# One-hots compared four tiles at a time, layers skipped in the first pass, first table loaded first

## The diff under test

`OH_PARTS` has three parts instead of two, and the host lays the row numbers out block by block, so that one part of a block is one contiguous piece. The first staging load is issued ahead of the first row numbers. PE skips layers 1 to 3 in the first pass by four branches on the loop's register; the memsets of their inputs are gone, and the counts of the semaphores are lowered by one. DVE makes four one-hot tiles with one `tensor_tensor` whose two operands are both broadcast, instead of four `tensor_scalar`.

```diff
-OH_PARTS = [(0, 5), (5, N_OH)]
+OH_PARTS = [(0, 2), (2, 5), (5, N_OH)]
...
             def load_ids(i, n):
                 t0, t1 = OH_PARTS[i]
-                src = ids_onehot[t0:t1, bass.ds(n * BLOCK, BLOCK)].partition_broadcast(P)
-                sp.dma_start(ids_b[:, t0:t1, :], src).then_inc(ids_ready[i], 16)
+                src = ids_onehot[bass.ds(n * (N_OH * BLOCK) + t0 * BLOCK, (t1 - t0) * BLOCK)].partition_broadcast(P)
+                sp.dma_start(ids_b[:, t0:t1, :].rearrange("p t b -> p (t b)"), src).then_inc(ids_ready[i], 16)
...
+            load_item(0)
             load_ids(0, 0)
-            load_item(0)
             load_item(1)
+            load_item(2)
             load_ids(1, 0)
-            load_item(2)
             load_item(3)
+            load_ids(2, 0)
...
-                layer1(n, 0)
+                with pe.If(n > 0):
+                    layer1(n, 0)
                 transpose_rows(n, 1, 0)
-                layer1(n, 1)
+                with pe.If(n > 0):
+                    layer1(n, 1)
                 interactions(n, 0)
                 transpose_rows(n, 1, 1)
-                layer2(n)
+                with pe.If(n > 0):
+                    layer2(n)
                 transpose_rows(n, 1, 2)
-                layer3(n)
+                with pe.If(n > 0):
+                    layer3(n)
...
-                    nc.vector.tensor_scalar(onehot[0:KROWS, at % OH_RING, :], ids_b[0:KROWS, t, :],
-                                            row_id[KTS[t]][0:KROWS, k:k + 1], None,
-                                            ALU.is_equal).then_inc(onehot_made, 1)
+                    if k % OH_CHUNK == 0:
+                        several = [KROWS, OH_CHUNK, BLOCK]
+                        here = at % OH_RING
+                        nc.vector.tensor_tensor(onehot[0:KROWS, here:here + OH_CHUNK, :],
+                                                ids_b[0:KROWS, t:t + 1, :].to_broadcast(several),
+                                                row_id[KTS[t]][0:KROWS, k:k + OH_CHUNK].unsqueeze(2).to_broadcast(several),
+                                                ALU.is_equal).then_inc(onehot_made, OH_CHUNK)
...
-            nc.vector.memset(xd_high[:, :].bitcast(F32), 0.0).then_inc(xd_high_ready, 1)
-            nc.vector.memset(xd_low[:, :].bitcast(F32), 0.0).then_inc(xd_low_ready, 1)
-            nc.vector.memset(zt_high[:, :, :].bitcast(F32), 0.0).then_inc(z_high_ready, 1)
-            nc.vector.memset(zt_low[:, :, :].bitcast(F32), 0.0).then_inc(z_low_ready, 1)
-            nc.vector.memset(h1_high[:, :, :].bitcast(F32), 0.0).then_inc(h1_high_ready, 2)
-            nc.vector.memset(h1_low[:, :, :].bitcast(F32), 0.0).then_inc(h1_low_ready, 2)
```

More of the change, by code:

```diff
@@ L154, in build @@
         rows_ready = [[sem(f"rows_ready{j}_{g}") for g in range(XB)] for j in range(2)]
-        ids_ready = [sem(f"ids_ready{i}") for i in range(2)]
+        ids_ready = [sem(f"ids_ready{i}") for i in range(len(OH_PARTS))]
         onehot_made = sem("onehot_made")
@@ L168, in build @@
         z_in = [sem(f"z_in{t}") for t in range(3)]
-        zt_ones = sem("zt_ones")
         z_high_ready = sem("z_high_ready")
@@ L277, in store_y @@
             def store_y(n):
-                sp.wait_ge(y_copied, n + 3)
+                sp.wait_ge(y_copied, n + 2)
                 sp.dma_start(y[:, bass.ds(n * BLOCK, BLOCK)], y_row).then_inc(y_out, 16)
             sp.dma_start(idx[:, 0:2, :], idx_rows[:, 0:2, :]).then_inc(idx_ready[0], 16)
+            load_item(0)
             load_ids(0, 0)
-            load_item(0)
             load_item(1)
+            load_item(2)
             load_ids(1, 0)
-            load_item(2)
             load_item(3)
+            load_ids(2, 0)
             sp.dma_start(idx[:, 2:SUBS, :], idx_rows[:, 2:SUBS, :]).then_inc(idx_ready[1], 16)
@@ L297, in _ @@
                 load_ids(part, 1)
-            sp.wait_ge(xd_low_ready, 2)
+            sp.wait_ge(xd_low_ready, 1)
             sp.wait_ge(xt_dense, 1)
             load_dense(1)
-            sp.wait_ge(zt_ones, 1)
             def steps(n, loads):
@@ L309, in steps @@
                         load_ids(part, n + 2)
-                    sp.wait_ge(xd_low_ready, n + 3)
+                    sp.wait_ge(xd_low_ready, n + 2)
                     sp.wait_ge(xt_dense, n + 2)
@@ L414, in layer1 @@
                     pe.wait_ge(split_low, len(ITEMS))
-                    pe.wait_ge(xd_high_ready, i + 1)
-                    pe.wait_ge(xd_low_ready, i + 1)
+                    pe.wait_ge(xd_high_ready, i)
+                    pe.wait_ge(xd_low_ready, i)
                 else:
-                    pe.wait_ge(y_copied, i + 1)
+                    pe.wait_ge(y_copied, i)
                 for m in range(2 * half, 2 * half + 2):
@@ L427, in layer1 @@
                         if m == 0 and t == 0:
-                            pe.wait_ge(z_high_ready, i + 1)
+                            pe.wait_ge(z_high_ready, i)
                             low_ready = (z_low_ready, i + 1)
@@ L526, in round_h1 @@
             def round_h1(n, i):
-                act.wait_ge(l1_done, n * 2 + (i + 3))
+                act.wait_ge(l1_done, n * 2 + (i + 1))
                 nc.scalar.activation(h1_high[:, 2 * i:2 * i + 2, :].rearrange("p t b -> p (t b)"),
@@ L531, in relu_h2 @@
             def relu_h2(n):
-                act.wait_ge(l2_done, n + 2)
+                act.wait_ge(l2_done, n + 1)
                 for m in range(2):
@@ L537, in copy_y @@
             def copy_y(n):
-                act.wait_ge(l3_done, n + 2)
+                act.wait_ge(l3_done, n + 1)
                 act.wait_ge(y_out, n * 16 + 16)
@@ L583, in _ @@
             rows_to_xt(0, 1, 0)
-            act.wait_ge(l1_done, 2)
             round_dense(0)
@@ L594, in _ @@
             act.wait_ge(z_low_ready, BLOCKS)
-            act.wait_ge(zt_ones, 1)
             read_products(act, (1,))
@@ L648, in dense_low @@
             def dense_low(n):
-                dve.wait_ge(xd_high_ready, n + 2)
+                dve.wait_ge(xd_high_ready, n + 1)
                 nc.vector.tensor_tensor(xd_low[:, :], xd_raw[:, :], xd_high[:, :].bitcast(F32),
@@ L653, in z_low @@
             def z_low(n):
-                dve.wait_ge(z_high_ready, n + 2)
+                dve.wait_ge(z_high_ready, n + 1)
                 nc.vector.tensor_tensor(zt_low[:, :, :], zt[:, :, :], zt_high[:, :, :].bitcast(F32),
@@ L684, in _ @@
                 nc.vector.memset(bank_c[i][:, :], 0.0).then_inc(g_evac, 1)
-            nc.vector.memset(xd_high[:, :].bitcast(F32), 0.0).then_inc(xd_high_ready, 1)
-            nc.vector.memset(xd_low[:, :].bitcast(F32), 0.0).then_inc(xd_low_ready, 1)
-            nc.vector.memset(zt_high[:, :, :].bitcast(F32), 0.0).then_inc(z_high_ready, 1)
-            nc.vector.memset(zt_low[:, :, :].bitcast(F32), 0.0).then_inc(z_low_ready, 1)
-            nc.vector.memset(h1_high[:, :, :].bitcast(F32), 0.0).then_inc(h1_high_ready, 2)
-            nc.vector.memset(h1_low[:, :, :].bitcast(F32), 0.0).then_inc(h1_low_ready, 2)
+            dve.sem_inc(h1_high_ready, 2)
+            dve.sem_inc(h1_low_ready, 2)
             dve.sem_inc(h2_ready, 2)
-            dve.sem_inc(y_copied, 2)
+            dve.sem_inc(y_copied, 1)
             dve.sem_inc(y_out, 16)
@@ L704, in _ @@
             dve.wait_ge(split_low, len(ITEMS))
-            nc.vector.memset(zt_flat, 1.0).then_inc(zt_ones, 1)
+            nc.vector.memset(zt_flat, 1.0).then_inc(z_low_ready, 1)
             make_onehots(1, 0, AHEAD // 2)
@@ L737 @@
         "idx_rows": ids.reshape(SUBS, SUB, N_SPARSE).transpose(1, 0, 2)[:, :, [f - 1 for f in ROW_FEATS]],
-        "ids_onehot": ids.T[[f - 1 for f in ONEHOT_FEATS]],
+        "ids_onehot": ids.T[[f - 1 for f in ONEHOT_FEATS]].reshape(N_OH, BLOCKS, BLOCK).transpose(1, 0, 2).reshape(-1),
         "W1d": np.stack([W1[0:DIM], W1[DIM + PAIRS:]]),
```

## The computation

```python
e = jnp.stack([tbl_0[ids[:, 0]], ..., tbl_25[ids[:, 25]]], axis=1)      # 2048 x 26 x 128
combined = jnp.concatenate([dense[:, None, :], e], axis=1)              # 27 features
interactions = jnp.einsum('bfd,bgd->bfg', combined, combined)
z = jnp.concatenate([dense, interactions[:, iu, ju]], axis=1)           # 128 + 351
h = jnp.concatenate([z, dense], axis=1)                                 # 607
h = jnp.maximum(h @ W_top1 + b_top1, 0.0)                               # 512
h = jnp.maximum(h @ W_top2 + b_top2, 0.0)                               # 256
y = h @ W_top3
```

## The kernel as it stood

| what | value |
|---|---|
| median of 3 runs | 402.0 us (401.13 to 402.07) |
| the profiled execution's own time, its span | 401.84 us, 399.8 us |
| busy: PE, DVE, ACT, POOL | 332.1, 250.6, 109.1, 264.9 us |
| one-hot compares, line 629, DVE | 576 tiles in the list, 180.9 us busy |
| gathers, line 344, POOL | 272, 264.2 us busy, mean 971 ns, idle before them 88.5 us, 79.5 of it issue |
| POOL's waits for PE's transposes | 7.6 us in 10 waits |
| mean busy share of the DMA engines, 20 to 40 us | 1.05 |
| bytes by hardware queue, by POOL's queue | 27.02 MB, 17.84 MB |

### One profiled run, no edit

One profiled execution on the slowest core, in us unless ns is written; L12 is line 12 of the kernel. 1 busy time (PEld: TensorE's weight loads), 2 busy tenths in 40 slices (PEclk: granted clock), 3 DMA queues, 4 the chain that ended last, 5 costly groups with the idle time before them and its releaser, 6 DMA issues.

```text
span 399.8 us, 14714 instructions
## 1 busy us (share of the span) xinstructions
PE 332.1 (83%) x6204; PEld 306.2 (77%) x6204; DVE 250.6 (63%) x679; ACT 109.1 (27%) x230; POOL 264.9 (66%) x279
## 2 busy tenths in 40 slices
PE   0267738669998999899989998999899989999157
PEld 0266628559997999799979997899789978997155
DVE  4469972328936893779367937793779386933101
ACT  1234341012432233223422342225222422242011
POOL 6777787575777777777777777777777777730000
PEclk9999978698999999999999999999999999999659
DMA  6999779224454457544444486438543554310300
GB/s 62 236 235 241 196 129 119 76 57 146 91 102 119 154 88 93 126 152 96 99 121 150 94 93 130 146 93 98 124 145 96 102 125 142 90 26 0 111 15 0
DMA packets 36230, 45.14 MB, mean 113 GB/s; under 512 B 18189, under 2 KB 29077, under 8 KB 36218
## 3 DMA queue, kind: packets, MB, share of 16 engines
q1 hardware_dynamic: 26974, 27.02, 33.8%
q0 software_dynamic: 8704, 17.84, 16.8%
q10 hardware_dynamic: 540, 0.13, 0.1%
HBM read 37.88 MB, written 7.09 MB: 112 GB/s over the span
## 4 chain that ended last, share of the span: by engine, by line
PE 75%; DMA 8%; DVE 7%; issue 4%; ACT 3%; SPq 2%; ACTq 0%
PE bank_oh L397 17%; PE bank_oh L398 15%; PE bank_c L380 13%; PE bank_m L409 7%; DMA stage<-tbl_dram 7%; PE bank_m L405 7%; PE bank_x L362 7%; PE bank_m L406 7%; DVE onehot L629 3%; PE bank_m L455 2%; DVE tab_low L613 2%; DVE XT L645 1%; SPq L227 1%; ACT stage L534 1%; DMA prods_dram<-stage 1%
## 5 line engine op out<-in xcount | busy, mean ns | idle before, releaser
L344 POOL DMA_INDIRECT rows<-tbl_dram,idx x272 | 264.2, 971 | 88.5 <-issue 79.5
L629 DVE TENSOR_SCALAR onehot<-ids_b,row_id 125x256 fp32r<-125x256 int32 x576 | 180.9, 389 | 13.7 <-DMA ids_b<-ids_onehot_dram 9.1
L397 PE MATMUL bank_oh<-onehot,tab_high 125*128 125x256 f32 x576 | 153.1, 302 | 29.0 <-DVE tab_low L613 17.1
L398 PE MATMUL bank_oh<-onehot,tab_low 125*128 125x256 f32 x576 | 146.3, 290 | 0.0
L397 PEld LDWEIGHTS bank_oh<-onehot,tab_high 125*128 125x128 f32 x576 | 113.8, 198 | 36.1 <-issue 21.0
L398 PEld LDWEIGHTS bank_oh<-onehot,tab_low 125*128 125x128 f32 x576 | 114.4, 199 | 0.0
L380 PE MATMUL bank_c<-XT 128*27 128x27 f32 x4096 | 52.3, 194 | 16.1 <-issue 6.5
L380 PEld LDWEIGHTS bank_c<-XT 128*27 128x27 f32 x4096 | 44.5, 104 | 25.2 <-issue 21.6
L500 ACT COPY XT<-bank_oh 128x256 f32<-128x256 f32 (+1 forms) x80 | 31.5, 482 | 92.1 <-PE bank_oh L398 92.1
L508 ACT COPY XT<-bank_x 128x512 f32<-128x512 f32 (+1 forms) x64 | 39.9, 624 | 23.4 <-PE bank_x L362 23.4
L639 DVE COPY stage<-bank_c 128x432 f32<-128x432 f32 x32 | 19.2, 604 | 40.1 <-PE bank_c L380 32.6
(11 more groups left out here) (42 smaller groups left out, 223.9 us busy)
## 6 DMA issues: line engine op xcount, KB each, us to landing
prods_dram<-stage SPq DMA_DIRECT2D x8, 864.0 KB
ids_b<-ids_onehot_dram SPq DMA_DIRECT2D x8, 640.0 KB, 10.6
rows<-tbl_dram,idx POOLq DMA_INDIRECT x272
ids_b<-ids_onehot_dram SPq DMA_DIRECT2D x8, 512.0 KB
stage<-tbl_dram SPq DMA_DIRECT2D x9, 448.0 KB
stage<-prods_dram SPq DMA_DIRECT2D x60, 31.5 KB
xd_raw<-dense_t_dram SPq DMA_DIRECT2D x8, 128.0 KB
stage<-prods_dram SPq DMA_DIRECT2D x32, 28.0 KB
```

The lines of the kernel that those rows point to most:

```text
L344: nc.gpsimd.indirect_dma_start(out=rows[:, j, at, :], out_offset=None, in_=tables[ROW_FEATS[at] - 1], in_offset=bass.IndirectOffsetOnAxis( ...
L397: nc.tensor.matmul(out, tab_high[0:KROWS, at, :], moving, start=(k == 0), stop=False)
L398: last = nc.tensor.matmul(out, tab_low[0:KROWS, at, :], moving, start=False, stop=(k == KTS[t] - 1))
L629: nc.vector.tensor_scalar(onehot[0:KROWS, at % OH_RING, :], ids_b[0:KROWS, t, :], row_id[KTS[t]][0:KROWS, k:k + 1], None, ALU.is_equal).th ...
```

## On the chip

The kernel now needs 11.2% more time.

The changed kernel took 446.2 us (median of 4 runs, 445.37 to 449.97) against 402.03 (401.13 to 402.07): ratio 1.112, 95% interval 1.106 to 1.119. It is 44 us slower.

The account below looks back on a forecast made before the run. POOL instead of PE was to set the end: a floor of 347 us + 32 of held-up gathers = 379, and 36 of tail make 415, put at 412 us since a part of the blocks will lose less. Range 391 to 438 us.

Parts of the forecast that it names:

- PE sets the end before, and POOL runs close behind with a floor of 347 us: Loop of the kernel before: PE waits for almost nothing; POOL, a gather every 1.25 us, has a floor of about 347 us.
- Skipped layers and the new load order take the kernel to 388 us if PE alone counts: First pass: skipping layers 1 to 3 saves some 13 us, load order 2 to 4; PE alone would end near 388.
- The 2 to 3 us set aside for the branches: PE's loop: eight passes of four branches may take back 2 or 3 us of the gain.
- DVE hardly gains, 1.2 us for four tiles against 1.28: One-hot compares on DVE: four tiles take 1.2 us in the changed kernel against 1.28 before.
- Isolated compares cost a gather 0.5 us each; in the long runs gather and compare take turns, 4 us per block: Lookups: two-operand compares hold up POOL's gathers, some 0.5 us each if isolated; 4 us per block, 32 us in all.
- POOL's end plus 36 us: End of the kernel: POOL ends at 379 us, and 36 us of tail make 415.
- A part of the blocks will lose less, so 412: Over the blocks: some lose less than the 4 us estimated, so the forecast is 412 us instead of 415.
- The strongest way to the other side: gathers fall in step with the compares, 390 us: Lookups: gathers lose under 1 us per block, skipped layers show whole, 390 us; faster by over 0.3% was given 0.30.

## Looking back

### Why the direction was right and the size too small

**The main cause.** The four-tile compares hold up POOL's gathers, and POOL then sets the end. The same 272 gathers took 324.8 us of POOL's time instead of 264.2, and the last was issued 56.5 us later (409.26 us instead of 352.75). With the compares alone put back to one-tile tensor_scalar the kernel took 383.5 us, and with the four-tile compares as the only change to the kernel before it took 452.5. The changed kernel took 446.2, against 402.0 before.

**How it works.** A gather that is issued while a long compare runs ends only 0.82 us after the compare's recorded end: in the changed kernel all gathers of over 1.1 us ended 0.81 to 0.83 us after the end of a DVE operation with two operands in SBUF. The next gather is issued 0.30 us later, so 1.12 us after that end. By then the next four-tile compare is nearly over and the one behind it has been running for 0.07 us (each starts 0.08 us before the recorded end of the last), and the gather waits for that one's end too. So gathers come every two compares, 2 x 1.136 = 2.27 us. With one tile per tensor_tensor the compares were 0.336 us apart and gathers came every 1.34, four compares (400.7 us in one run). With a useless memset between four-tile compares the distance was 1.22, one gather in four was late, and the kernel took 416.6 us, 30 less than without the memsets.

With two tiles per tensor_tensor it was DVE that gave way. Undisturbed, these compares were 0.602 us apart, of which neither two (1.20) nor three (1.81) fit the gather's 1.25. But a gather and a compare then start together, the gather kept its 0.94 us, and the compare behind it came 0.64 us later instead of 0.60: the two locked into step at 1.25 us, at next to no loss in the lookups (388.2 us in one run). The tensor_scalar compares of before gave way too, by 0.2 us per gather, and cost the gathers next to nothing. So the loss of the gathers goes by how the two periods fit, and neither by DVE's busy time nor by the number of compares.

The Trainium skill (SBUF — State Buffer, Who interferes with whom and Summary: rules for kernel authors) says that a tensor_tensor with both inputs in SBUF contends with a POOL instruction that reads SBUF, that tensor_scalar can do so in its two-port modes, that an instruction with at most one input in SBUF, outside those modes, does not, and that the one that comes second blocks until the first is done. The trace agrees where POOL comes second: the gathers read their row numbers from SBUF and took up to 1.98 us, and a 1,024-column tensor_scalar (0.753 us) held them up to 1.61. It agrees, too, where one of DVE's inputs is in PSUM: a gather issued 0.39 us into the second remainder of h1 (at 175.44 us, with the tensor_scalar compares put back) took 0.95 us. Where POOL comes first the measurement differs: a gather is under way for 0.94 of every 1.25 us, and yet none of the 144 four-tile compares took over 1.228 us against a least of 1.161. DVE is not held for the length of a gather here. Where it is held at all, it is for a part of one: 0.2 us of 0.94 with the one-tile tensor_scalar, 0.04 us with the two-tile tensor_tensor.

**The steps of the prediction.**

- *PE sets the end before, and POOL runs close behind with a floor of 347 us.* Right. With the compares put back the last gather was issued at 345.76 us and PE set the end, with POOL nearly level.
- *Skipped layers and the new load order take the kernel to 388 us if PE alone counts.* Right, a little too careful. It measured 383.5 us; block 1 started at 65.6 us instead of 89.6. The 2 to 3 us set aside for the branches were not there: the block period stayed at 40.6 us against 40.5.
- *DVE hardly gains, 1.2 us for four tiles against 1.28.* Nearly: 1.136 us from one four-tile compare to the next, against some 1.25 for four one-tile compares, 0.2 us of which is what a gather took from DVE. The small error in the first number may have mattered: with compares 1.22 us apart only one gather in four was late.
- *Isolated compares cost a gather 0.5 us each; in the long runs gather and compare take turns, 4 us per block.* This is the step that failed. In the long runs there is one gather to two compares and not to one: it becomes due 0.07 us after a compare has begun and loses 1.03 us each time. A run of 12 compares alone cost 5.5 us, and a block 7.4. Outside the long runs the price was lower than forecast, in the block read 0.8 us for each of two pairs of compares and nothing for the third. POOL's busy time grew by 60.6 us instead of 32.
- *POOL's end plus 36 us.* Right, 34.6. With 60.6 in place of 32 the same sum gives 347 + 60.6 + 36 = 443.6 us, beside 446.2 measured.
- *A part of the blocks will lose less, so 412.* Without a reason, and wrong: no block lost less than 6.4 us, and the gathers of the first pass lost 16. There the compares and the table remainders, as long as they, follow each other without a gap from 25 to 42 us, which the sum of 4 us per block left out.
- *The strongest way to the other side: gathers fall in step with the compares, 390 us.* It did not come with four tiles. It is what happened with two tiles per compare, 388.2 us, where DVE gave way to the gathers.

**What stays open.** Why the four-tile compares alone in the kernel before cost 7.5 us more of gather time than in the changed kernel (mean 1222 ns against 1194): the trace shows it in the later blocks (7.7 to 9.8 us lost per 34 gathers against 6.4 to 8.4) and not in the first pass, but not the reason. Which of the two gives way when a gather and a DVE operation start almost together: with two tiles the compare did, with the memsets a gather issued 0.07 us ahead of a compare was held by it to 2.05 us. Why the gathers under the 1,024-column tensor_scalar ended up to 1.07 us after it, and not always 0.82. And whether an instruction with one SBUF operand, longer than the 512 columns (0.69 us) of the remainders of h1 and as slow per column, would hold a gather; with those the gathers kept 0.95 us or less. The kernels with one tile and with two tiles per tensor_tensor ran once each.

### What to carry to other kernels

Before DVE instructions are merged into longer ones, look at what POOL does meanwhile: where it issues indirect DMAs and has little slack (here 7.6 us of waits in 400), a saving in DVE's busy time can cost far more on POOL. Read the distance between the merged instructions and the period of the gathers as two clocks: with one and with four tiles per tensor_tensor the gathers came at the smallest multiple of the first that is not below the second. It is no sure forecast: from the undisturbed 0.602 us of two tiles it gives 1.81, and 1.25 was measured, since DVE gave way by 0.04 us. So try the sizes in between, and look in the trace at which of the two engines is held: here a gather also took 0.2 us from DVE in the kernel before. And time the parts of a change apart; here 17 us of gain lay under 52 us of loss.

### What was not expected of the hardware

- Longer is not monotonically worse: with 1, 2 and 4 tiles per tensor_tensor the kernel took 400.7, 388.2 and 446.2 us, with gathers every 1.34, 1.25 and 2.27 us in the lookups.
- A tensor_scalar on int32 row numbers takes 0.342 us for 256 columns and 0.754 for 1,024, so 0.54 ns per further column; the tensor_tensor takes 0.418 and 1.218, so 1.04 ns. The tensor_scalar is twice as fast per column, and 0.20 us of its 0.342 do not grow with the columns. The change could not gain from that, because it left the faster form.
- Work without use on DVE, a memset ahead of each four-tile compare, made the kernel 30 us faster.
- With one-tile tensor_scalar compares the same contention cost DVE 0.2 us per gather and POOL next to nothing; with four-tile tensor_tensors it cost DVE nothing that shows and POOL 1.03 us per gather in the long runs.
